# A two-layer adaptive FFN kernel: first stage by halves, one mask operation a block, weights staged at once, and a ring of five for the second layer's weights

## The chip, the core and the metric

The kernel runs on one core of a Trainium2 chip. The metric is the device time of one execution in microseconds, the median of three runs. The engines are TensorE (PE; its weight loads are PEld), VectorE (DVE), ScalarE (ACT), GpSimd (POOL) and SyncE (SP). Each runs its own instructions in order; they wait for each other by semaphores, which this kernel sets by hand. DMAs are issued by SP, ACT and POOL.

## What is computed

The input x is 32 sequences of 128 tokens of 128 features. Both layers add to x. The change touches the first layer up to its experts, and where the second layer's weights are staged. Cut to that:

```python
# layer 0, conditioning: prefix, postfix or cloze pooling by attention
scores = einsum(tanh(x @ W1 + b1), v)                      # 32 x 128
mask = l <= j (type 0), l >= j (type 1), l != j (type 2)   # per sequence
p = softmax(where(mask, scores, -1e30))                    # 128 x 128 a sequence
pooled = (p @ x) / count(mask)
# layer 0, FFN: router to 2 of 14 experts, and 2 shared experts
gates = softmax(pooled @ router_w);  top 2, renormalised
expert(h) = silu((h / rms(h) * rms_w) @ W1) @ W2           # 128 -> 256 -> 128
x = x + sum(gate * expert(pooled)) + shared experts(pooled)
# layer 1: x @ W[category] + b, router to 2 of 8 gated experts with biases
```

## The kernel before

**Stages.** x is kept whole in SBUF, 32 blocks (one a sequence) of 128 tokens. A *quarter* `q` is four blocks (`QB`), there are eight (`NQ`). A *group* `g` is 16 blocks, quarters 0 to 3 or 4 to 7. Up to about 28 us x is loaded and transposed, tanh and the scores are taken for all 32 blocks, and DVE finds each row's maximum by seven doubling steps from the left and the right. Then comes, for group 0 and after it for group 1:

- four quarters of attention: `exponent(q)` on PE adds the row maximum (four fp32 matmuls, L446) and two mask matmuls (L448, L449) in a PSUM bank; ACT takes exp; `pool_mm(q)` on PE (L458, fp32) sums; DVE divides into `pooled` (L1110 to L1113); ACT squares (`squares`, L745). DVE makes two mask tiles a block (L965, L967), two quarters ahead. In the same loop ACT (`split0`, L731, L732) and DVE (`split0`, L975, L978) split two experts' fp32 weights a quarter into high and low fp16 halves in `rec0`;
- ACT's square root (with a table load), DVE's normalise (L1126), high halves on ACT (L767), low halves on DVE (L1134), transposes on PE, logits;
- `route(0, g)` on DVE (L1047 to L1100), with `rank_mm` on PE. It ends in slot indices (L1083), the list of each tile's expert and the gate weights (L1100).

Behind the slot indices of group 0 POOL scatters the rows of that group to DRAM, and likewise for group 1.

**Shared experts.** From 115 us PE runs the up and down matmuls of the two shared experts in eight turns (L520 to L522, L537 to L539), ACT silu (L775), DVE the high and low halves of the hidden values (L1147, L1149) and the sum into x (L1155). In turn `k` ACT and DVE also split the second layer's weights of one expert and four category matrices (`split_w`, L782 to L786 and L1163 to L1168). A turn's first L1147 waits for the down matmuls of the turn before.

**Loads.** SP issues all of them in order: x, 16 experts through a ring of six (`RAWS`; slot free when DVE has split it), the zero fill of the DRAM rows behind the sixth, then the second layer's weights through a ring of two, first allowed when `s_rec0` is 16. From 178 us on the routed experts run tile by tile, with their records loaded by SP once all of `split_w` is done; then layer 1 in the same manner.

Of the kernel before, what the change touches and what calls it, by code (L numbers as in the profile page):

```python
# [18 lines left out]
ALU = mybir.AluOpType  # L19
ACT = mybir.ActivationFunctionType  # L20
AX = mybir.AxisListType
F32 = mybir.dt.float32
# [20 lines left out]
QB = 4  # L43
NQ = B // QB
# [19 lines left out]
RAWS = 6  # L64
RRING = 8

# [3 lines left out]
NCONST = C_VMASK + 2 * 4 * B  # L70
# [5 lines left out]
def constants():  # L76
# [5 lines left out]
    c[:, C_DELTA:C_DELTA + P] = p[:, None] - p[None, :]  # L82
# [5 lines left out]
    vm = c[:, C_VMASK:].reshape(P, 2, 4, B)  # L88
# [7 lines left out]
def build(nc, x, ptype, cat, cw1, cb1, cv, rtr0, rms, w1, w2, rms_s, w1s, w2s, cW, cb,  # L96
# [4 lines left out]
    with ExitStack() as ctx:  # L101
# [3 lines left out]
        def sem(name):  # L105
# [22 lines left out]
        raw1 = wr[:, :, :].rearrange("p a c -> p (a c)")[:, 0:2 * 2 * STG].bitcast(F32).rearrange(  # L128
            "p (s c) -> p s c", s=2)
# [13 lines left out]
        mk = hf[:, :, QB * P:2 * QB * P].bitcast(BF16).rearrange("p s (k c) -> p s k c", k=2)  # L143
        ys = sb("y_rows", [P, YRING, HALVES, D])
        raw0 = wr[:, :, :].rearrange("p a c -> p (a c)")[:, 0:RAWS * 4 * F].bitcast(F32).rearrange(
            "p (s c) -> p s c", s=RAWS)
# [12 lines left out]
        mx = rowr[0:B, 0:4, :, :].rearrange("p s h c -> p s (h c)").bitcast(F32)  # L159
        mrow = sb("row_max", [B, P])  # L160
# [7 lines left out]
        ptc, ptb = sb("ptype_col", [B, 1], I32), sb("ptype_all", [P, B], I32)  # L168
        catr = sb("cat_row", [1, B], I32)
        selc = sb("sel_col", [B, 4])  # L170
# [5 lines left out]
        rr = sb("rms_recip", [P, B])  # L176
        squares_out = hlo[:, 1, :].bitcast(F32)
        vrows, ssb = xt32[0:56, 2 * P:3 * P], xt32[0:B, 3 * P:4 * P]
# [35 lines left out]
        s_const = sem("s_const"); s_small = sem("s_small"); s_late = sem("s_late"); s_av = sem("s_av"); s_x = [sem(f"s_xin{q}") for q in range(NQ)]  # L214
        s_zero = sem("s_zero"); s_zfill = sem("s_zfill"); s_pads = sem("s_pads"); s_tab = sem("s_tab")
        s_dve = sem("s_dve"); s_ms = sem("s_ms"); s_act = sem("s_act")
        s_raw0 = [sem(f"s_raw0_{i}") for i in range(RAWS)]; s_rec0 = sem("s_rec0"); s_rec0hi = sem("s_rec0hi")
        s_raw1 = [sem(f"s_raw1_{i}") for i in range(2)]; s_rec1hi = sem("s_rec1hi"); s_rec1 = sem("s_rec1")
# [30 lines left out]
        def _(sp):  # L249
            sp.dma_start(cst[:, :], const).then_inc(s_const, 16)  # L250
            for q in range(2):
                sp.dma_start(xs[:, QB * q:QB * q + QB, 0:D],
                             x[QB * q:QB * q + QB].rearrange("b p d -> p b d")).then_inc(s_x[q], 16)
            sp.dma_start(cw1s[:, :], cw1).then_inc(s_small, 16)
            sp.dma_start(ptc[:, :], ptype.rearrange("(a o) -> a o", o=1)).then_inc(s_small, 16)
            sp.dma_start(ptb[:, :], ptype.rearrange("(o a) -> o a", o=1).broadcast_to([P, B])).then_inc(s_small, 16)
            for q in range(2, NQ):
                sp.dma_start(xs[:, QB * q:QB * q + QB, 0:D],
                             x[QB * q:QB * q + QB].rearrange("b p d -> p b d")).then_inc(s_x[q], 16)
            for e in range(E0):  # L260
# [3 lines left out]
                sp.dma_start(raw0[:, e % RAWS, 0:F], a).then_inc(s_raw0[e % RAWS], 16)  # L264
                sp.dma_start(raw0[:, e % RAWS, F:2 * F].rearrange("p (c n) -> p c n", c=FC),
                             b_.rearrange("(c p) n -> p c n", p=P)).then_inc(s_raw0[e % RAWS], 16)
                if e == RAWS - 1:
                    sp.wait_ge(s_zero, 1)
                    for g in range(G):
                        n = zeros.shape[1]  # L270
# [1023 lines left out]
```

## Time and profile before

| | us |
|---|---|
| median of 3 runs (549.92 to 551.23) | 550.53 |
| the profiled execution | 547.62 |
| its span, first to last instruction | 545.8 |
| DVE, PE, ACT, POOL busy | 390.5, 388.1, 249.6, 265.7 |
| first normalise, group 0 and group 1 | 52.74, 94.36 |
| first matmul of the shared experts | 115.18 |
| first tile's copy of layer 0 | 179.0 |

Times inside the execution are counted from the span's start. A timeline row has start, length, engine, line, operation, output from inputs with shapes, count, and in brackets the idle time before it and who ended it. A length holds the instruction's latency: the next one on the engine may start before it ends, so costs in a row of work are read from start to start. The page's line numbers are those of the kernel before.

### The profile page before, as it was taken

The numbers are of one execution on the slowest core, as the hardware profiler recorded it, in microseconds if no ns is written. First come the engines' busy times: TensorE is split into PE (matmuls) and PEld (weight loads), VectorE is DVE, ScalarE is ACT, GpSimd is POOL, SyncE is SP. The second block draws the span as 40 slices with busy tenths as digits, with TensorE's granted clock in tenths as the row PEclk, the third lists the DMA queues.
The fourth block names the chain that finished last, engine by engine and source line by source line (L and its number), as shares of the span: only waits on it lengthen the run. The fifth ranks groups of instructions, "written<-read, shape, count | busy, mean of one in ns | idle before, by whom it ended". The sixth has DMA issues, their size and how long they took to land.

```text
span 545.8 us, 12504 instructions
## 1 busy us (share of the span) xinstructions
PE 388.1 (71%) x4060; PEld 319.3 (58%) x4062; DVE 390.5 (72%) x1009; ACT 249.6 (46%) x612; POOL 265.7 (49%) x276
## 2 busy tenths in 40 slices
PE   6693495378776999899998928924999899991000
PEld 2272374335555888787885725723999799990000
DVE  3458786778887688767888678671988778888221
ACT  2266157244442666465654414412676576760000
POOL 6000047777760000067725777777772057724773
PEclk9856556569997999989996555556999999996555
DMA  9973013314443899979952118114899969944221
GB/s 241 400 278 115 1 38 105 120 52 123 146 141 112 263 310 329 343 221 339 349 181 73 55 53 304 50 54 150 269 337 332 327 231 334 357 137 127 83 83 54
DMA packets 108304, 103.94 MB, mean 190 GB/s; under 512 B 10256, under 2 KB 88160, under 8 KB 108256
## 3 DMA queue, kind: packets, MB, share of 16 engines
q1 hardware_dynamic: 42336, 58.17, 30.9%
q10 hardware_dynamic: 57408, 28.32, 17.6%
q0 software_dynamic: 8512, 16.85, 9.9%
q8 instruction: 24, 0.39, 0.3%
q14 instruction: 24, 0.20, 0.1%
HBM read 34.53 MB, written 32.51 MB: 123 GB/s over the span
## 4 chain that ended last, share of the span: by engine, by line
PE 47%; DVE 21%; issue 9%; ACT 6%; DMA 5%; POOL 5%; SPq 3%; ACTq 1%; POOLq 0%; DVEq 0%
POOL records L380 5%; PE ps L582 5%; PE ps L583 5%; PE ps L584 5%; PE ps L673 4%; DMA expert_out<-y_rows 3%; PE ps L598 3%; PE ps L561 3%; PE ps L600 3%; PE ps L599 3%; PE ps L446 2%; DVE hidden_hi L1197 2%; PE ps L419 2%; DVE y_rows L1211 2%; PE ps L458 2%
## 5 line engine op out<-in xcount | busy, mean ns | idle before, releaser
L367 POOL DMA_INDIRECT rows<-rows_hl,slot_index x128 | 131.6, 1028 | 103.1 <-DVE slot_index L1083 64.7
L380 POOL DMA_INDIRECT records<-expert_out,slot_index x96 | 92.4, 962 | 85.7 <-DMA expert_out<-y_rows 57.4
L803 ACT COPY xt<-ps 128x512 f16<-128x512 f16 x108 | 63.2, 589 | 66.4 <-PE ps L561 47.1
L380 POOL DMA_INDIRECT xT<-expert_out,slot_index x32 | 32.4, 1012 | 82.6 <-DMA expert_out<-y_rows 73.2
L561 PE MATMUL ps<-ident,row_ring 128*128 128x128 f16 x432 | 42.0, 223 | 12.9 <-issue 12.1
L582 PE MATMUL ps<-xt,record_ring 128*128 128x256 f16 x160 | 44.4, 277 | 3.8 <-ACT xt L803 3.2
L582 PE MATMUL ps<-xt,hT 128*128 128x256 f16 x152 | 42.1, 277 | 3.5 <-ACT xt L803 3.0
L583 PE MATMUL ps<-xt,record_ring 128*128 128x256 f16 x160 | 44.2, 276 | 0.0
L584 PE MATMUL ps<-xt,record_ring 128*128 128x256 f16 x160 | 44.2, 276 | 0.0
L1202 DVE TENSOR_TENSOR hidden_lo<-hidden,hidden_hi 128x512 f16<-128x512 f32 x60 | 41.8, 696 | 2.0
L561 PEld LDWEIGHTS ps<-ident,row_ring 128*128 128x128 f16 x432 | 33.3, 100 | 15.9 <-issue 12.2
L598 PE MATMUL ps<-record_ring,hidden_hi 128*128 128x128 f16 x224 | 41.7, 219 | 1.2 <-DVE y_rows L1211 1.1
L583 PE MATMUL ps<-xt,hT 128*128 128x256 f16 x152 | 42.1, 277 | 0.0
L584 PE MATMUL ps<-xt,hT 128*128 128x256 f16 x152 | 42.0, 276 | 0.0
L598 PE MATMUL ps<-hT,hidden_hi 128*128 128x128 f16 x208 | 38.9, 220 | 4.2 <-DVE hidden_lo L1204 2.6
L599 PE MATMUL ps<-record_ring,hidden_hi 128*128 128x128 f16 x224 | 41.7, 219 | 0.0
L600 PE MATMUL ps<-record_ring,hidden_lo 128*128 128x128 f16 x224 | 41.6, 219 | 0.0
L600 PE MATMUL ps<-hT,hidden_lo 128*128 128x128 f16 x208 | 38.8, 219 | 0.0
L599 PE MATMUL ps<-hT,hidden_hi 128*128 128x128 f16 x208 | 38.8, 219 | 0.0
L810 ACT ACTIVATE hidden<-ps 128x512 f32<-128x512 f32 x60 | 36.0, 600 | 5.9 <-PE ps L584 5.9
L1191 DVE SCALAR_TENSOR_TENSOR hidden<-ps,record_ring,hidden 128x256 f32<-128x256 f32 x48 | 20.9, 478 | 21.1 <-ACT hidden L814 21.1
L1238 DVE SCALAR_TENSOR_TENSOR x_rows<-records,gate_weights,x_rows 128x128 f32<-128x128 f32 x48 | 16.7, 347 | 26.1 <-DMA records<-expert_out,slot_index 26.0
(231 smaller groups left out, 1235.5 us busy)
## 6 DMA issues: line engine op xcount, KB each, us to landing
row_ring<-rows ACTq DMA_DIRECT2D x54, 256.0 KB, 4.3
expert_out<-y_rows ACTq DMA_DIRECT2D x54, 256.0 KB
record_ring<-records SPq DMA_DIRECT2D x24, 418.0 KB
hT<-records SPq DMA_DIRECT2D x24, 418.0 KB
record_ring<-records SPq DMA_DIRECT2D x32, 256.0 KB, 3.4
rows<-cond_w SPq DMA_DIRECT2D x2, 3840.0 KB, 17.5
hT<-records SPq DMA_DIRECT2D x28, 256.0 KB
record_ring<-in_L_ffn_w SPq DMA_DIRECT2D x28, 128.0 KB, 2.5
```

Source lines behind the costliest of these rows:

```text
L367: nc.gpsimd.indirect_dma_start(rows_d[g], bass.IndirectOffsetOnAxis(ap=idx[:, l, k, b:b + 1], axis=0), hl[:, b, :], None).then_inc(s_scat[ ...
L380: nc.gpsimd.indirect_dma_start(gathered(l, b)[:, k, :], None, y_d[g], bass.IndirectOffsetOnAxis(ap=idx[:, l, k, b:b + 1], axis=0)).then_in ...
L561: mm = pe.transpose(bank16(b)[:, (k * HALVES + h) * P:(k * HALVES + h + 1) * P], rowr[:, slot, h, k * D:k * D + D], ident16[:, :])
L582: pe.matmul(o, wh, xt[:, b, 0, :], start=True, stop=False, skip_group_check=True)
L583: pe.matmul(o, wh, xt[:, b, 1, :], start=False, stop=False, skip_group_check=True)
L584: mm = pe.matmul(o, wl, xt[:, b, 0, :], start=False, stop=True, skip_group_check=True)
L598: pe.matmul(o, hh4[:, slot % HRING, f:f + P], w2h, start=(c == 0), stop=False, skip_group_check=True)
L599: pe.matmul(o, hh4[:, slot % HRING, f:f + P], w2l, start=False, stop=False, skip_group_check=True)
L600: mm = pe.matmul(o, hlo4[:, slot % HRING, f:f + P], w2h, start=False, stop=(c == FC - 1 and l == 0), skip_group_check=True)
L803: nc.scalar.copy(xt[:, b, :, :].rearrange("p k s -> p (k s)"), bank16(b)[:, 0:2 * SLOTS]).then_inc(s["xt"], 1)
L810: nc.scalar.activation(hf[:, b, 0:FC * SLOTS], bank(2 + 2 * b), ACT.Silu, scale=INV).then_inc(s["silu"], 1)
L1202: v.tensor_tensor(hlo4[:, slot % HRING, 0:W], h32, hh4[:, slot % HRING, 0:W], ALU.subtract).then_inc(s["lo"], 1)
```

## The change

Row maximum: scores, maximum and selection are made for 16 sequences at a time (`scores(h)`, `row_max(h)`), the maximum by two scans; the result is kept as three bf16 parts in 96 rows, so that PE's broadcast is bf16. Masks: the sign of row minus column is compared with the type's code and scaled in one operation, and all eight quarters have their own tile (in `rec1`). Order: quarters 4 and 5 of the exponents are asked for ahead of group 0's transposes, and the weight splits are moved, on ACT behind group 0 and on DVE into group 1 and behind its route. Loads: all 16 experts have their own place; SP issues them in a row, the zero fill behind them, and the second layer's weights through five slots, three of them in `xT`, which is free when all low halves are written. The cut diff:

```diff
+RAWS1 = 5
-    c[:, C_DELTA:C_DELTA + P] = p[:, None] - p[None, :]
+    c[:, C_DELTA:C_DELTA + P] = np.sign(p[:, None] - p[None, :])
+        def raw1(e):
+            k = e % RAWS1
+            return raw1w[:, k, :] if k < 2 else xT[:, (k - 2) * STG:(k - 1) * STG]
 # SP
-                if e >= RAWS:
-                    sp.wait_ge(s_rec0, e - RAWS + 1)
-            sp.wait_ge(s_rec0, E0)
+            sp.wait_ge(s_rec0, 10)
             for e in range(E1):
-                if e >= 2:
-                    sp.wait_ge(s_rec1, e - 1)
+                if e == 2:
+                    sp.wait_ge(s_hlo, NQ)
+                if e >= RAWS1:
+                    sp.wait_ge(s_rec1, e - RAWS1 + 1)
 # PE
                 for j in range(QB):
-                    pe.matmul(o[:, j * P:j * P + P], ident[0:B, b:b + 1].broadcast_to([B, P]), mrow[:, :],
+                    pe.matmul(o[:, j * P:j * P + P], rowsel[0:96, r:r + 1].broadcast_to([96, P]), mparts[:, h, :],
                               start=(j == 0), stop=False, skip_group_check=True)
-                pe.matmul(o, identb[:, :], mk[:, q % 2, 0, :], start=False, stop=False, skip_group_check=True)
-                mm = pe.matmul(o, identb[:, :], mk[:, q % 2, 1, :], start=False, stop=True, skip_group_check=True)
+                mm = pe.matmul(o, identb[:, :], mk[:, q, :], start=False, stop=True, skip_group_check=True)
+            pe.wait_ge(s_tanh, 2)
+            pe.transpose(bank(3)[:, 0:56], vrows[:, :], ident[0:56, 0:56]).then_inc(s_vt, 1)
 # ACT
+            squares(3)
+            rms(0)
+            for q in range(4):
+                hidden_hi(q)
+            split0(0)
+            split0(1)
+            weights_exp(4)
+            weights_exp(5)
+            for i in range(2, 6):
+                split0(i)
+            route_act(0, 0)
+            for q in range(4, 8):
+                if q >= 6:
+                    weights_exp(q)
+                squares(q)
+                if q < 7:
+                    for i in range(6 + 4 * (q - 4), min(10 + 4 * (q - 4), E0)):
+                        split0(i)
+            act.wait_ge(s_rec0, E0)
 # DVE
-                    v.tensor_scalar(mk[:, q % 2, 0, j * P:j * P + P], deltab[:, :], selb[:, 3, b:b + 1], 0.0,
-                                    ALU.mult, ALU.max)
-                    ins = v.tensor_scalar(mk[:, q % 2, 1, j * P:j * P + P], identb[:, :], selb[:, 2, b:b + 1],
-                                          None, ALU.mult)
+                    ins = v.tensor_scalar(mk[:, q, j * P:j * P + P], deltab[:, :], selb[:, 3, b:b + 1], BIG,
+                                          ALU.is_equal, ALU.mult)
+                v.tensor_tensor_scan(left[:, 1:P + 1], scan, scan, LOW, ALU.max, ALU.max)
+                link(v.tensor_tensor_scan(right[:, P - 1::-1], scan[:, ::-1], scan[:, ::-1], LOW, ALU.max, ALU.max))
+            for g in range(G):
+                for q in range(q0, q0 + 4):
+                    pool_divide(q)
+                    if g == 0 and q == 0:
+                        for k in range(NQ // 2, NQ):
+                            masks(k)
+                    if g == 0 and q == 2:
+                        row_max(1)
+                        late_constants()
+                    if g >= 1:
+                        for k in range(3):
+                            split0(3 * (q - q0) + k)
+                rms_scale(g)
...
+                route(0, g)
+            for i in range(12, E0):
+                split0(i)
```

On PE, the first two exponents and the first pooling. Before (`row_max` is the fp32 maximum, `hidden` the masks or the exponentials):

```order
L446 MATMUL ps<-row_max,constants 128x128 [waits s_mk,s_max]
L446 MATMUL ps<-row_max,constants 128x128 x3
L448 MATMUL ps<-hidden,identb 128x512
L449 MATMUL ps<-hidden,identb 128x512
L446 MATMUL ps<-row_max,constants 128x128 [waits s_mk]
L446 MATMUL ps<-row_max,constants 128x128 x3
L448 MATMUL ps<-hidden,identb 128x512
L449 MATMUL ps<-hidden,identb 128x512
L458 MATMUL ps<-x_rows,hidden 128x129 [waits s_pt]
```

PE in the changed kernel, from the fourth exponent to the fourth pooling (L476 and L478 are an exponent, L433 the scores of half one, L442 their transpose, L487 pooling):

```order
L476 MATMUL ps<-row_max_parts,row_select 128x128 [waits s_pt,s_mk,s_max]
L476 MATMUL ps<-row_max_parts,row_select 128x128 x3
L478 MATMUL ps<-records,identb 128x512
L433 MATMUL ps<-hidden_hi,xt 16x128 [waits s_ssb,s_tanh,s_vsel]
L433 MATMUL ps<-hidden_hi,xt 16x128 x3
L487 MATMUL ps<-x_rows,hidden 128x129 [waits s_pooled,s_pt]
L487 MATMUL ps<-x_rows,hidden 128x129 x3
L442 MATMUL ps<-constants,row_ring 128x16 [waits s_sT,s_ssb]
L487 MATMUL ps<-x_rows,hidden 128x129 [waits s_pooled,s_pt]
```

One mask matmul is gone, and the second half's scores and their transpose stand between the poolings.

On DVE, from the end of group 1's route to the shared experts. Before (`small` and `gate_weights` end the route):

```order
L1099 SCALAR_TENSOR_TENSOR gate_weights<-small 128x16 [waits s_dve]
L1100 SCALAR_TENSOR_TENSOR gate_weights<-small 128x16
L1147 CAST hidden_hi<-hidden 128x1024 [waits s_sS,s_dve]
L1149 TENSOR_TENSOR hidden_lo<-hidden,hidden_hi 128x1024 [waits s_sHi]
L1147 CAST hidden_hi<-hidden 128x1024 [waits s_sS]
```

and in the changed kernel (`cond_w` holds the last six experts' fp32 weights):

```order
L1187 SCALAR_TENSOR_TENSOR gate_weights<-small 128x16
L1061 SCALAR_TENSOR_TENSOR records<-cond_w,vector_cols,records 128x256 [waits s_rec0hi,s_dve]
L1064 SCALAR_TENSOR_TENSOR records<-cond_w,records 128x2x128
L1061 SCALAR_TENSOR_TENSOR records<-cond_w,vector_cols,records 128x256 [waits s_rec0hi]
L1064 SCALAR_TENSOR_TENSOR records<-cond_w,records 128x2x128
L1061 SCALAR_TENSOR_TENSOR records<-cond_w,vector_cols,records 128x256 [waits s_rec0hi]
L1064 SCALAR_TENSOR_TENSOR records<-cond_w,records 128x2x128
L1061 SCALAR_TENSOR_TENSOR records<-cond_w,vector_cols,records 128x256 [waits s_rec0hi]
L1064 SCALAR_TENSOR_TENSOR records<-cond_w,records 128x2x128
L1256 CAST hidden_hi<-hidden 128x1024 [waits s_sS]
```

Four experts' low halves now stand between the route and the shared experts.

On ACT, in the changed kernel, ahead of and behind the exp of the route (L767; L807 are squares, L820 and L821 a weight split, L796 the exp of attention):

```order
L796 ACTIVATE hidden<-ps,scores_t 128x128 [waits s_pool,s_sT,s_arg]
L796 ACTIVATE hidden<-ps,scores_t 128x128 x3
L820 ACTIVATE records<-hT,vector_cols 128x256 [waits s_raw0_0]
...
L767 ACTIVATE expd<-diff_scaled 128x16x14 [waits s_diff0]
L768 ACTIVATE small<-small 128x16
L807 ACTIVATE hidden_lo,sum_sq<-xT 128x128 [waits s_ssq,s_pooled]
L807 ACTIVATE hidden_lo,sum_sq<-xT 128x128 x3
L820 ACTIVATE records<-record_ring,vector_cols 128x256 [waits s_raw0_1]
```

The squares of quarter 4 (L807, first after the route) wait for its division on DVE, and the splits and later exps are queued behind them.

## Rows read from the trace of the kernel before

**Rows 1.** Windows, 28 to 178 us: span, busy us (instructions) by engine, clock, DMA

```profile
28.00:178.00 150.00, 99.77 (x816) 74.73 (x817) 115.24 (x279) 70.09 (x187) 68.01 (x64) 0.69 0.35 110
```

**Rows 2.** Timeline of PE, scores, first exponent, mask and pooling

```profile
19.54 2.20 PE L428 MATMUL ps<-hidden_hi,xt 128*32 128x128 f32 x16
...
27.58 2.07 PE L446 MATMUL ps<-row_max,constants 32*128 32x128 f32 x8 [5.03 <-DVE row_max L1005]
...
32.95 0.64 PE L449 MATMUL ps<-hidden,identb 128*128 128x512 bf16 x1
33.38 1.93 PE L458 MATMUL ps<-x_rows,hidden 128*128 128x129 f32 x8
```

**Rows 3.** Timeline of DVE, masks, row maximum, division and one weight split

```profile
12.05 0.25 DVE L967 TENSOR_SCALAR hidden<-identb,sel_all 128x128 bf16<-128x128 bf16 x1
12.22 0.25 DVE L965 TENSOR_SCALAR hidden<-deltab,sel_all 128x128 bf16<-128x128 bf16 x1
...
21.78 0.28 DVE L985 COPY xt<-ps 32x128 f32<-32x128 f32 x1 [7.20 <-PE ps L428]
...
27.19 0.34 DVE L1005 SCALAR_TENSOR_TENSOR row_max<-row_ring,sel_col,row_max 32x128 f32<-32x128 f32 x1
...
35.34 0.16 DVE L1110 TENSOR_TENSOR pool_recip<-ps,count 128x4 f32<-128x4 f32 x1 [3.29 <-PE ps L458]
...
36.36 0.47 DVE L975 SCALAR_TENSOR_TENSOR records<-record_ring,vector_cols,records 128x256 f16<-128x256 f32 x1
...
37.09 0.47 DVE L975 SCALAR_TENSOR_TENSOR records<-record_ring,vector_cols,records 128x256 f16<-128x256 f32 x1
```

**Rows 4.** Timeline of DVE, first normalise of each group and last gate weight

```profile
52.74 1.29 DVE L1126 TENSOR_TENSOR xT<-xT,rms_recip 128x512 f32<-128x512 f32 x2
...
94.36 1.29 DVE L1126 TENSOR_TENSOR xT<-xT,rms_recip 128x512 f32<-128x512 f32 x2
...
118.16 0.17 DVE L1100 SCALAR_TENSOR_TENSOR gate_weights<-small 128x16 f32<-128x16 f32 x1
```

**Rows 5.** Timeline of ACT, exp, weight splits, last squares, table load

```profile
33.62 1.14 ACT L754 ACTIVATE hidden<-ps,scores_t 128x128 f32<-128x128 f32 x4 [0.37 <-PE ps L449]
34.63 0.53 ACT L731 ACTIVATE records<-record_ring,vector_cols 128x256 f16<-128x256 f32 x1
...
35.34 0.52 ACT L731 ACTIVATE records<-record_ring,vector_cols 128x256 f16<-128x256 f32 x1
...
49.62 0.31 ACT L745 ACTIVATE hidden_lo<-xT 128x128 f32<-128x128 f32 x1 [2.49 <-DVE xT L1113]
...
50.91 1.28 ACT L764 ACT_TABLE_LOAD   x1
```

**Rows 6.** Shared stage: chain at its start, first casts of turns, and waits

```profile
115.18 0.59 PE ps L520
...
119.12 0.80 DVE L1147 CAST hidden_hi<-hidden 128x1024 f16<-128x1024 f32 x1 [0.79 <-ACT hidden L775]
...
126.30 0.69 DVE L1147 CAST hidden_hi<-hidden 128x1024 f16<-128x1024 f32 x1 [1.48 <-PE ps L539]
...
133.14 0.83 DVE L1147 CAST hidden_hi<-hidden 128x1024 f16<-128x1024 f32 x1 [0.82 <-PE ps L539]
...
140.11 0.83 DVE L1147 CAST hidden_hi<-hidden 128x1024 f16<-128x1024 f32 x1 [0.82 <-PE ps L539]
...
168.61 0.69 DVE L1147 CAST hidden_hi<-hidden 128x1024 f16<-128x1024 f32 x1 [0.88 <-PE ps L539]
...
ACT records L782 <- DMA record_ring<-in_L_cond_W: 20.2, 6, 3.9
...
DVE hidden_hi L1147 <- PE ps L539: 6.5, 7, 1.5
```

**Rows 7.** Windows, the granted clock (after the engines) at the start and in attention

```profile
0.00:24.00 24.00, 16.93 (x66) 7.33 (x66) 8.27 (x44) 7.24 (x11) 9.37 (x20) 1.00 0.99 307
...
26.00:44.00 18.00, 16.09 (x61) 13.14 (x63) 12.02 (x56) 11.19 (x44) 0.00 (x0) 0.50 0.68 256
```

More of the change, by code:

```diff
@@ L403, in _, with scores, scores_T @@
             pe.wait_ge(s_const, 16)
+            def scores(h):
+                pe.wait_ge(s_vsel, 1)
+                pe.wait_ge(s_tanh, h + 1)
+                if h >= 1:
+                    pe.wait_ge(s_ssb, h)
+                for bb in range(4):
+                    at = (4 * h + bb) * B + HB * h
+                    mm = pe.matmul(bank(4)[0:HB, 0:P], vsel[:, at:at + HB], attn[:, h, bb * P:bb * P + P],
+                                   start=(bb == 0), stop=(bb == 3))
+                mm.then_inc(s_sc, 1)
+            def scores_T(h):
+                pe.wait_ge(s_ssb, h + 1)
+                if h >= 1:
+                    pe.wait_ge(s_sT, h)
+                pe.transpose(bank(5)[:, 0:HB], ssb[:, h, :], ident[0:HB, 0:HB]).then_inc(s_sTp, 1)
             for q in range(NQ + 1):
@@ new lines, in _ @@
+            hidden_T(0)
+            hidden_T(1)
+            pe.wait_ge(s_sT, 2)
+            logits(0)
+            hidden_T(2)
+            logits(1)
+            hidden_T(3)
+            logits(2)
+            logits(3)
+            pool_mm(4)
+            rank_mm(0, 0)
+            pool_mm(5)
+            exponent(6)
+            exponent(7)
+            pool_mm(6)
+            pool_mm(7)
+            pe.wait_ge(s_idx[0], 1)
+            for q in range(4, 7):
+                hidden_T(q)
+                if q >= 5:
+                    logits(q - 1)
@@ L509, in shared_up @@
+            hidden_T(7)
+            logits(6)
+            logits(7)
+            rank_mm(0, 1)
             def shared_up(k, j):
@@ L696, in _ @@
         def _(act):
-            chain = [0]
-            def link(ins):
-                chain[0] += 1
-                ins.then_inc(s_act, 1)
-                act.wait_ge(s_act, chain[0])
             def copy_xT(q):
@@ new lines, in _, with weights_exp @@
+                if q == 4:
+                    act.wait_ge(s_av, 16 * 8)
+                    tanh(0)
+            tanh(1)
+            def weights_exp(q):
+                act.wait_ge(s_arg, q + 1)
+                act.wait_ge(s_sT, q * QB // HB + 1)
+                if q >= 2:
+                    act.wait_ge(s_pool, q - 1)
+                for j in range(QB):
+                    b = QB * q + j
+                    ins = nc.scalar.activation(PT[:, q % 2, j * P:j * P + P], bank(6 + q % 2)[:, j * P:j * P + P],
+                                               ACT.Exp, bias=sT[:, b:b + 1], scale=-1.0)
+                ins.then_inc(s_pt, 1)
@@ L770, in shared_silu @@
+            rms(1)
+            for q in range(4, 8):
+                hidden_hi(q)
+            route_act(0, G - 1)
             def shared_silu(n):
```

435 lines of the change are left out of this document (214 added, 221 removed).

## The prediction

> **What bounds the kernel now.** I first looked at the part that the change touches, 28 to 178 us, in the windows view [rows 1]: attention, normalisation and routing of two groups of 16 sequences, one behind the other, to 118 us, then the two shared experts beside the split of the second layer's weights. No engine is full: DVE, the busiest, has 115.24 of 150 us. So chains of waits bound both stages. From 178 us on the code is unchanged; a gain ahead of it is a shift.
>
> The second view is the timeline by engine. In attention each quarter needs four fp32 broadcast matmuls of the row maximum, two mask matmuls, exp on ACT, the pooling matmul and the division on DVE; PE paces it [rows 2]. DVE then runs a chain that nothing in the change shortens: first normalise to last gate weight [rows 4]. In group one that is 94.36 to 118.16 and the 0.1 to the next start, 23.9 us. The first shared matmul follows at 115.18, behind the slot indices, and DVE's first cast at 119.12 [rows 6].
>
> In the shared stage the waits view shows two things [rows 6]: ACT waited 20.2 us for the second layer's weights, and DVE 6.5 us in seven places for the down-projection matmuls (L539). The first looks like the larger prize. But DVE's casts, the step that sets the pace, come 6.84 us apart (126.30 to 133.14) where the weights were there already, and 6.97 us apart (133.14 to 140.11) where ACT had waited. The period is a ring of its own: two casts and two subtractions, then the down matmuls, then the next cast. The DMA lies beside it.
>
> **The change, part by part, as a sum on the profiled run (547.62 us, span 545.8).** I walk forward and give my time for each landmark.
>
> *Start.* The x loads are issued earlier, by the two small loads that leave their queue. I count 0.3 us for it (0 to 1). PE gets the scores of half zero in the middle: half of the 16 matmuls of 2.20 us [rows 2], 1.1, and a small transpose, 0.2. Before, the second half of the scores, which waits for the second tanh, began at about 20.6 (19.54 + 1.1); now that tanh is done 1.0 later, at 21.6. The row maximum of half zero starts near 16.8, beside the remaining transposes. Before, maximum and selection took 21.78 to 27.5, 22 instructions at 0.26 [rows 3]. Now there are 13, two of them scans of 128 elements. The trace has no scan of this length; I bound one by 0.17, a mask instruction on 128 elements, and 0.65, one of the two operations of 512 columns in the normalise row [rows 4]. With eleven at 0.26 that is 3.2 to 4.2 us, and I take 3.7, nearer to the other 128-element steps. It ends at 20.5 and is hidden: the first exponent now waits for the second tanh (21.6) and the vector transpose, and starts at 21.8, not at 27.58.
>
> *Group zero's attention.* An exponent is four 128-column bf16 matmuls and one of 512. L449 is one of 512 columns, and the pooling starts 0.43 behind it (32.95 to 33.38) [rows 2]. So an exponent is some 0.86 at half clock in place of 2.07 + 2 x 0.43, and half of that at full clock. A mask instruction repeats every 0.17 (12.05, 12.22) [rows 3], so one instead of two a block removes 32 x 0.165 = 5.3 us from DVE. Masks 0 to 3 lie under the x loads. Masks 4 to 7, 16 x 0.165 = 2.6, now stand between the divisions of quarters zero and one. Division takes 1.02 (35.34 to 36.36) [rows 3]. With PE at full clock: exp of quarter zero at 22.5 (1.01 each [rows 5]), pooling ends 24.7 (half of 1.93, and its latency), division to 25.8, masks to 28.45, divisions one and two to 30.5, row maximum of half one to 34.3, late constants (eight instructions of few columns, which before ran under PE's first exponent; 2.1 at 0.26 each, and I take 1.35, since they are narrower) to 35.65, division three to 36.7. DVE never waits in this. The last square starts at 36.8; from there to the first normalise took 49.62 to 52.74 = 3.1 us, and the table load in it isn't taken away [rows 4, 5]. So normalise starts at **39.9, 12.8 earlier** than 52.74.
>
> *Group zero's route.* From normalise to the gates nothing changes: 23.9 as in group one, so it ends at 63.8. The logits come 10 us into it. DVE does nothing else in that time.
>
> *Group one: most is given back here.* PE and ACT can run quarters four and five under the route, but their two divisions wait for its end. ACT stands in the square of quarter four behind them, and everything is queued behind that. From 63.8: division and hand-over 1.1; square four 1.27; four weight splits on ACT at 0.71 [rows 5] 2.8; square five 1.27; four splits 2.8; exp six 1.1 (at 74.2); pooling at half clock 1.93; division 1.1; square six 1.27; two splits 1.4; exp seven 1.1; pooling 2.0; division 1.1; last square to normalise 3.1. The sum is 23.3, and 0.3 for hand-overs: normalise at 87.45, where before it stood at 94.36. The gain is down from 12.8 to **6.9 us**.
>
> *In front of the shared experts.* Route one ends 23.9 later, at 111.35. Then DVE splits four more experts, each 0.73 (36.36 to 37.09), 2.9 us; PE and ACT both wait for all sixteen. Before, these splits stood in the attention loops and PE started with the slot indices, 3.1 us ahead of the end of the route on DVE. So the first shared matmul starts at 114.3 instead of 115.18. **Gain left: 0.9 us.** This is the cover that is lost: 2.9 + 3.1 us moved from beside other work onto the path.
>
> *Ring of five.* Slots two to four are free once group one's low halves are written, and SP loads ahead; no DMA is left in ACT's way. The period stays 6.84, from the ring of DVE and PE above. From 119.12 to 168.61 are seven periods, 49.5 us; now 7.18 for the first (119.12 to 126.30) and 6 x 6.84, 48.2. **Gain 1.3 us.** The last down matmuls follow an idle PE as before, and SP's record loads follow the last split as before.
>
> *Loads and zero fill.* All first-layer weights are issued in a row and the zero fill behind them. They are long done when ACT needs them (46 us) and the scatter (60 us). Scatter starts 13 us earlier and isn't waited for by the first tiles in either kernel. I count nothing, and at most 1 us for contention with the small loads.
>
> Sum: -0.9 - 1.3 = **-2.2 us**, 545.4 for the profiled run. It stood 2.9 below the median of 550.53; on the median 548.3.
>
> **The clock, which the sum rests on.** The granted clock was full (2.4 GHz) until 24 us and half (1.2 GHz) from 26 to 44 us [rows 7]; between them PE stood idle for 5.03 us, up to the first exponent [rows 2]. Between 22 and 29.5 us PE now works about three quarters of the time, with no gap over 1 us, so I take full clock there. At half clock each pooling costs 0.9 more, an exponent 0.4, the scores of half one 0.9; walked again, the second pooling and the third are late and normalise starts at 43.6, not 39.9: 3.7 us later, all of it on the path. The Trainium skill ("TensorE: Matmul & The Clock Gate", Part 1: The HAM clock gate) says that the default state is throttled and that activity releases it. By that rule the busier PE would keep the full clock and the sum stand at 548.3; if the rule failed here it would be 552.0. The trace agrees in the one change that these rows hold: the clock fell behind an idle stretch.
>
> **Rivals.**
> 1. *Half clock in group zero's attention* (the slower side). Place: 22 to 29.5 us; it decides if the clock falls before the third pooling. [...] Against: the idle stretch of 5 us that brought it down is gone. Price 3.7: 548.3 + 3.7 = 552.0, slower than before.
> 2. *The shared stage was really bound by the weights.* If PE's down matmuls also start earlier, the period falls to DVE's own work: 3.8 for the casts and subtractions, 0.6 for the residual, 1.6 for the splits, 6.1 with hand-overs. Seven periods at 0.75 less: 5.2 more, 543. Against it: in the period without a DMA wait DVE still waited for L539.
> 3. *Overlap doesn't give back, since group one's order runs better* (squares and splits fall under the pooling of others, x arrives a full us earlier): 1.5 to 2.5 us more, 546.
> 4. *The order in group one costs more*: scans at the upper bound, small hand-overs in fifteen steps: 1.2 to 2.2 back, 549.5 to 550.5, no measurable change.
>
> **Chances.** The forecast (546.5 to 549.4, a third of a per cent and more faster) 0.46; rival 1 0.18; rival 2 0.05; rival 3 0.12; rival 4 0.19. About 0.2%, 1.1 us, is what a measurement of this kernel can tell from no change. Faster: forecast, rivals 2 and 3 less the edge, 0.60. Same: rival 4 and edges, 0.22. Slower: 0.18. For 8 in 10 the range takes in rivals 1, 3 and 4: 545.3 to 552.3.
>
> **What would show it.** In the new profile: granted clock full from 22 to 30 us; first normalise (DVE, xT from xT and rms_recip) near 40, and in group one near 87.5; ACT idle ahead of the square of quarter four until about 65; four pairs of record splits on DVE directly ahead of the first shared cast; no DMA among ACT's waits in the shared stage and casts still 6.8 us apart; from the last pair's cast to the end 377 us as before (545.8 - 168.61). Wrong would make it: DVE idle between 25 and 36 us, a scan over 0.6 us, a cast period under 6.6, or a tile stage that changes its length.

## The result, and the profile after

The changed kernel is slower, not faster: 551.79 us median of 20 runs (547.93 to 554.67) against 548.60 median of 20 runs of the kernel before (544.79 to 551.23). The ratio is 1.0054, 95% interval [1.0032, 1.0077]. Two more comparisons (below) gave 1.0028 [0.9999, 1.0057] and 1.0051 [1.0026, 1.0077]. Weighted together they are 1.0046, some 2.5 us. The forecast was 548.3, 2.2 us faster, in a range of 545.3 to 552.3. That range counts from the 550.53 of the first three runs; against the 548.60 of the twenty it would end at 550.4. So 551.79 lies inside it only by the higher start, and the sign is wrong either way. The profiled execution took 551.46 us, its span is 549.5.

The windows view of the changed kernel, 28 to 178 us, answers to [rows 1]:

```profile
28.00:178.00 150.00, 79.47 (x756) 59.28 (x756) 111.87 (x256) 66.67 (x181) 71.86 (x64) 0.70 0.36 122
```

PE lost 20 us of work, DVE 3.4, ACT 3.4, and the stretch as a whole did not get shorter. So I go along the chain. First ACT's timeline at the start:

```profile
0.74 0.42 ACTq L770 DMA_DIRECT2D ptype_all<-in_itok_B  x1
1.20 0.97 ACTq L772 DMA_DIRECT2D ptype_col<-in_itok_B  x2
...
6.53 1.28 ACT L761 ACT_TABLE_LOAD   x1 [6.53 <-issue]
8.22 0.58 ACT L761 COPY xT<-ps 128x512 f32<-128x512 f32 x1 [0.41 <-PE ps L450]
...
22.89 0.69 ACT L779 ACTIVATE hidden_hi<-ps,b_rep 128x512 f32<-128x512 f32 x1 [1.14 <-PE ps L458]
```

and the waits of the first 12 us:

```profile
PE ps L450 <- DMA x_rows<-in_x: 7.1, 1, 7.1
```

The same three in the kernel before:

```profile
4.71 1.28 ACT L707 ACT_TABLE_LOAD   x1 [4.71 <-issue]
6.26 0.58 ACT L707 COPY xT<-ps 128x512 f32<-128x512 f32 x1 [0.27 <-PE ps L411]
...
PE ps L411 <- DMA x_rows<-in_x: 5.1, 1, 5.1
```

All of it is now 1.8 to 2.0 us late, and the second tanh (L779) begins at 22.89. The small loads of the patient types, two on SP's queue before and three now, went to the head of ACT's, ahead of the table load. Then DVE's timeline, from the scores of half zero to the shared experts:

```profile
18.92 0.28 DVE L1071 COPY row_ring<-ps 16x128 f32<-16x128 f32 x1 [4.23 <-PE ps L433]
19.24 0.41 DVE L1073 TENSOR_TENSOR_SCAN row_ring<-row_ring 16x128 f32<-16x128 f32 x1
19.58 0.39 DVE L1074 TENSOR_TENSOR_SCAN row_ring<-row_ring 16x128 f32<-16x128 f32 x1
...
27.48 0.16 DVE L1194 TENSOR_TENSOR pool_recip<-ps,count 128x4 f32<-128x4 f32 x1 [2.78 <-PE ps L487]
...
42.75 0.69 DVE L1211 TENSOR_TENSOR xT<-xT,rms_recip 128x512 f32<-128x512 f32 x1
...
66.69 0.16 DVE L1194 TENSOR_TENSOR pool_recip<-ps,count 128x4 f32<-128x4 f32 x1
...
79.09 0.16 DVE L1194 TENSOR_TENSOR pool_recip<-ps,count 128x4 f32<-128x4 f32 x1 [5.92 <-PE ps L487]
...
86.11 0.16 DVE L1194 TENSOR_TENSOR pool_recip<-ps,count 128x4 f32<-128x4 f32 x1 [3.72 <-PE ps L487]
...
90.46 0.69 DVE L1211 TENSOR_TENSOR xT<-xT,rms_recip 128x512 f32<-128x512 f32 x1
...
114.20 0.17 DVE L1187 SCALAR_TENSOR_TENSOR gate_weights<-small 128x16 f32<-128x16 f32 x1
114.41 0.48 DVE L1061 SCALAR_TENSOR_TENSOR records<-cond_w,vector_cols,records 128x256 f16<-128x256 f32 x1
...
121.39 0.69 DVE L1256 CAST hidden_hi<-hidden 128x1024 f16<-128x1024 f32 x1 [3.97 <-ACT hidden L864]
...
128.62 0.69 DVE L1256 CAST hidden_hi<-hidden 128x1024 f16<-128x1024 f32 x1 [1.48 <-PE ps L601]
...
170.02 0.69 DVE L1256 CAST hidden_hi<-hidden 128x1024 f16<-128x1024 f32 x1 [0.88 <-PE ps L601]
```

A scan takes 0.3 to 0.4 from start to start. The normalises stand at 42.75 and 90.46 (52.74 and 94.36 in [rows 4]), so of 10 us gained 3.9 are left. The four experts' splits follow the last gate weight, and PE's timeline shows who waits for them:

```profile
117.47 0.61 PE L582 MATMUL ps<-hT,records 128*128 128x512 f16 x1 [9.79 <-DVE records L1064]
```

That is 2.3 us later than the 115.18 of [rows 6]. The waits of 118 to 182 us have no DMA among ACT's any more, and DVE's is the same as before:

```profile
ACT hidden L864 <- DVE hidden_lo L1258: 21.9, 6, 3.7
...
DVE hidden_hi L1256 <- PE ps L601: 6.6, 7, 1.5
```

### The profile page after: what moved, and what is told of

Its sections match the earlier page's. It is cut to its first block, busy times and chain, and to the rows that moved or that the text cites. A ratio compares the mean times of both kernels' runs of the same rounds, so it can differ in the third digit from the quotient of the medians.

```text
span 549.5 us, 12409 instructions
## 1 busy us (share of the span) xinstructions
PE 370.5 (67%) x4023; PEld 306.2 (56%) x4023; DVE 387.9 (71%) x980; ACT 249.2 (45%) x614; POOL 268.9 (49%) x277
## 4 chain that ended last, share of the span: by engine, by line
PE 48%; DVE 22%; issue 10%; ACT 7%; DMA 6%; POOL 5%; ACTq 1%; POOLq 0%; DVEq 0%; SPq 0%
POOL records L400 5%; PE ps L644 5%; PE ps L645 5%; PE ps L646 5%; DMA expert_out<-y_rows 4%; PE ps L735 4%; PE ps L660 3%; PE ps L662 3%; PE ps L661 3%; PE ps L623 3%; DVE hidden_hi L1256 2%; DVE hidden_lo L1258 2%; DVE hidden_hi L1306 2%; PE ps L599 2%; DVE y_rows L1320 2%
## 5 line engine op out<-in xcount | busy, mean ns | idle before, releaser
L387 POOL DMA_INDIRECT rows<-rows_hl,slot_index x128 | 134.8, 1053 | 96.8 <-DVE slot_index L1170 58.6
L644 PE MATMUL ps<-xt,record_ring 128*128 128x256 f16 x160 | 45.0, 281 | 4.9 <-ACT xt L893 4.1
L645 PE MATMUL ps<-xt,record_ring 128*128 128x256 f16 x160 | 44.8, 280 | 0.0
L646 PE MATMUL ps<-xt,record_ring 128*128 128x256 f16 x160 | 44.7, 279 | 0.0
L644 PE MATMUL ps<-xt,hT 128*128 128x256 f16 x152 | 41.5, 273 | 2.6 <-ACT xt L893 2.2
L646 PE MATMUL ps<-xt,hT 128*128 128x256 f16 x152 | 41.4, 273 | 0.0
L645 PE MATMUL ps<-xt,hT 128*128 128x256 f16 x152 | 41.4, 273 | 0.0
L1313 DVE SCALAR_TENSOR_TENSOR hidden_lo<-hidden,hidden_hi 128x512 f16<-128x512 f32 x48 | 33.9, 706 | 1.7
```

Source lines behind the costliest of these rows:

```text
L387: nc.gpsimd.indirect_dma_start(rows_d[g], bass.IndirectOffsetOnAxis(ap=idx[:, l, k, b:b + 1], axis=0), hl[:, b, :], None).then_inc(s_scat[ ...
L644: pe.matmul(o, wh, xt[:, b, 0, :], start=True, stop=False, skip_group_check=True)
L645: pe.matmul(o, wh, xt[:, b, 1, :], start=False, stop=False, skip_group_check=True)
L646: mm = pe.matmul(o, wl, xt[:, b, 0, :], start=False, stop=True, skip_group_check=True)
```

## How much of a profile is chance

Both kernels were profiled three times in all.

> The changed kernel once more, nothing edited. It tells which landmarks of its first profile are the program's and which are chance. Landmarks there: first x copy on ACT 8.22 us (6.26 in the kernel before), first normalise 42.75, second 90.46, first shared matmul 117.47, last pair's first cast 171.9, and 377.6 from there to the end (375.3 in the kernel before). Theory A (late start is the program's): the first x copy comes at 8.0 to 8.4 again and the time is 0.3 to 0.8% over the kernel before. Theory B (chance in the DMA queues): it comes anywhere from 6.3 to 8.3. For the tile stage I expect chance: the stretch from the last pair's cast to the end lies between 375 and 379, not always above that of the kernel before.

> The changed kernel a third time, nothing edited, to bring its time against the kernel before and its tile stage nearer than chance. First two: ratio 1.0054 [1.0032, 1.0077] and 1.0028 [0.9999, 1.0057]; last pair's cast to the end 377.6 and 374.3 us, second normalise 90.46 and 88.75. Theory A (late start and lost cover, less the ring's gain, are all there is): ratio 1.001 to 1.006, tile stage anywhere from 374 to 379, first normalise 41 to 43.

> The kernel before once more, nothing edited, for a second profile. It tells how much of each landmark is chance. First profile: first x copy 6.26 us, first normalise 52.74, first shared matmul 115.18, last pair's first cast 170.5, 375.3 from there to the end. In five profiles of the changed kernel and its variants that last stretch was 374.3 to 378.5 (mean 376.8). Theory A (the tile stage varies by chance in both): 374 to 379 here. Rival B (the change has made the tile stage 1.5 us longer): 374 to 376 again.

> The kernel before a third time, nothing edited, for its profile. First two: first normalise 52.74 and 51.04, first shared matmul 115.18 and 113.49, casts from first to last pair 51.4 and 53.0, the rest 375.3 and 376.2. Theory A: casts 51.4 to 54, since the ring of two has the loads of the weights close behind it and chance decides whether they are late; tile stage 374 to 379.

Landmarks in us, first, second and third profile. The *last cast* is the sixteenth and last of the shared experts' casts to the high half (L1147, in the changed kernel L1256); the expectations call it the last pair's. What runs from it to the end I call the tile stage.

| | kernel before | changed kernel |
|---|---|---|
| first x copy on ACT | 6.26, 6.18, 6.32 | 8.22, 8.12, 8.27 |
| second tanh begins | 19.94, 19.17, 19.46 | 22.89, 21.97, 22.87 |
| first normalise | 52.74, 51.04, 51.34 | 42.75, 41.04, 42.75 |
| second normalise | 94.36, 92.68, 92.96 | 90.46, 88.75, 90.45 |
| first shared matmul | 115.18, 113.49, 113.77 | 117.47, 115.79, 117.48 |
| first cast, last cast | 119.1, 170.5; 117.4, 170.4; 117.7, 170.1 | 121.4, 171.9; 119.7, 170.4; 121.4, 172.0 |
| last cast to the end | 375.3, 376.2, 376.8 | 377.6, 374.3, 377.5 |
| span | 545.8, 546.6, 546.9 | 549.5, 544.7, 549.5 |

Timed again, the kernel before stood at 0.9979 [0.9936, 1.0021] and 1.0039 [1.0009, 1.0070] of itself, so a single ratio of this kernel holds 0.2 to 0.4% of chance. The changed kernel was over 1 all three times (548.69 and 549.80 us in the later two), though one of the intervals reaches 1. The third comparison and the retiming at 1.0039 were made together: 549.80 against 548.86 us, only 0.2% apart. That the change gives no gain is clear; that it costs as much as 0.5% is less so.

Three things follow. The late first copy is the program's, not chance: three times 1.9 to 2.0 us. The profile that I reckoned from was itself an unlucky one, with its first normalise 1.4 to 1.7 us behind the other two. Some 0.9 of that lies behind its second tanh: 32.8 us from there to the normalise, against 31.9 in the other two, and the granted clock from 40 to 44 us was 0.50 in it and 1.00 in them. And the tile stage, unchanged in code, varies by 3 us (by 7, 372.9 to 379.8, with the variants below); on the means it is 376.1 before and 376.5 after, so no part of the result is seen there, and one of 1 us could hide in it.

The means also give the account by stages: first normalise 9.5 us earlier, second 3.4 earlier, first shared matmul 2.8 *later*, last cast 1.1 later, end 1.5 later. The times say 2.5; the 1.0 between them is within the scatter of the tile stage, and I could not bring it closer.

## The start: three small loads

```diff
             for q in range(NQ):
-                if q == 1:
+                if q == 2:
                     sp.dma_start(cw1s[:, :], cw1).then_inc(s_small, 16)
+                    for h in range(2):
+                        sp.dma_start(ptc[:, h:h + 1], ptype[HB * h:HB * h + HB].rearrange("(a o) -> a o", o=1)).then_inc(s_pt0, 16)
+                    sp.dma_start(ptb[:, :], ptype.rearrange("(o a) -> o a", o=1).broadcast_to([P, B])).then_inc(s_pt0, 16)
...
-            act.dma_start(ptb[:, :], ptype.rearrange("(o a) -> o a", o=1).broadcast_to([P, B])).then_inc(s_pt0, 16)
-            for h in range(2):
-                act.dma_start(ptc[:, h:h + 1], ptype[HB * h:HB * h + HB].rearrange("(a o) -> a o", o=1)).then_inc(s_pt0, 16)
```

> The three small loads of the patient types go back from ACT's queue to SP's, behind two x loads and the load of cond_w1, as in the kernel before; all else as changed. Theory A (these three loads, issued by ACT ahead of its table load, hold up the start: the table load began at 6.53 and not 4.71, and the first x load landed at 7.1 and not 5.1): first x copy on ACT at 6.3 to 6.8, first normalise 1.5 to 2.8 earlier (40 to 41.3), the whole 1.5 to 2.8 us faster than the changed kernel, so level with the kernel before. Rival B (GpSimd's ten small loads, which now start 1.6 us earlier, hold up the x load): table load of ACT earlier by 1.4, but first x copy still at 8 and no gain. Rival C (the start's lateness is hidden later): first copy early, end unchanged.

In the next, GpSimd's large memset stands ahead of its ten small loads again:

```diff
+            nc.gpsimd.memset(zeros[:, :], 0.0).then_inc(s_zero, 1)
             nc.gpsimd.memset(mx[:, :, :], LOW).then_inc(s_pads, 1)
```

> As the run before it, and GpSimd's large memset goes back ahead of its small loads too, so that these start at 4.6 and not 3.0. Theory A: no more than 0.3 us beyond the run with the SP loads alone. Rival B (GpSimd's loads are the cause): this one brings the 1.5 to 2.8 us, the run with the SP loads alone does not. It may also cost: vector transpose and zero fill wait for GpSimd's loads and memset; the transpose started at 23.7 behind the second tanh, its loads landed some 14 us in, so I expect no cost.

ACT's timeline with the three loads on SP:

```profile
4.65 1.28 ACT L764 ACT_TABLE_LOAD   x1 [4.65 <-issue]
6.45 0.59 ACT L764 COPY xT<-ps 128x512 f32<-128x512 f32 x1 [0.51 <-PE ps L453]
```

In its waits the first x load is there at 5.3 us again, not 7.1, and so are the constants, SP's very first load, which DVE waits for (first line the changed kernel, then the loads on SP):

```profile
DVE ident L1022 <- DMA constants<-in_constants: 5.4, 1, 5.4
...
DVE ident L1022 <- DMA constants<-in_constants: 4.3, 1, 4.3
PE ps L453 <- DMA x_rows<-in_x: 5.3, 1, 5.3
```

So the place of the three loads is the cause of the late table load. The edit also puts the load of cond_w1 behind the second x load instead of the first, and that part was not tried alone. The constants are issued ahead of both and came late too, which speaks for the three loads as the cause of the late x as well; how they hold up another queue's load stays open. GpSimd's order adds 0.1 (first copy at 6.34), so rival B is out. The second tanh came at 21.09 and 21.24 and the first normalise at 40.96 and 40.30, as theory A wanted. The whole is less clear: 548.35 us (ratio 1.0013 [0.9987, 1.0039]) and 549.38 (1.0012 [0.9983, 1.0042]) beside 548.69 (1.0028) of the unedited kernel on the same chip. The sign fits, the size is within chance; that the gain reaches the end is not shown by the times.

The clock is in these profiles too. From the second tanh to the first normalise the changed kernel takes 19.86, 19.07 and 19.88 us. The second profile starts 0.9 us earlier as a whole; inside this stretch what sets it apart is the granted clock of TensorE. Windows of the first:

```profile
24.00:26.00 2.00, 1.21 (x12) 0.76 (x11) 0.64 (x4) 1.46 (x6) 0.00 (x0) 1.00 0.77 233
26.00:28.00 2.00, 2.00 (x13) 1.94 (x13) 0.45 (x3) 0.71 (x3) 0.00 (x0) 0.54 0.94 289
28.00:30.00 2.00, 2.00 (x14) 1.87 (x13) 2.00 (x11) 1.38 (x9) 0.00 (x0) 0.60 1.02 404
30.00:32.00 2.00, 2.00 (x18) 1.48 (x16) 1.93 (x11) 0.92 (x4) 0.00 (x0) 1.00 1.02 411
```

and of the second:

```profile
24.00:26.00 2.00, 1.21 (x13) 1.17 (x13) 0.00 (x0) 1.80 (x7) 0.00 (x0) 1.00 0.87 262
26.00:28.00 2.00, 2.00 (x21) 1.67 (x19) 1.92 (x9) 0.85 (x6) 0.00 (x0) 1.00 0.98 337
28.00:30.00 2.00, 1.23 (x11) 0.90 (x10) 1.96 (x13) 1.45 (x8) 0.00 (x0) 1.00 1.02 407
```

The same program, with the same 1.1 to 1.2 us of PE work in each 2 us ahead of it, fell to half clock (1.2 GHz) for about 4 us in one execution and kept the full one (2.4 GHz) in another. The price is 0.8 us. The eight edited kernels, here and below, fall on the same two lengths: 19.06 or 19.07 us in the three where the clock stayed full, 19.87 to 20.00 us in the five where it fell.

## The lost cover: four splits on the path

```diff
                     if g >= 1:
-                        for k in range(3):
-                            split0(3 * (q - q0) + k)
+                        for i in ((0, 1, 2), (3, 4, 5, 6, 7, 8), (9, 10, 11, 12, 13), (14, 15))[q - q0]:
+                            split0(i)
-            for i in range(12, E0):
-                split0(i)
```

> The four expert splits that DVE does behind group one's route move into its idle time ahead of the divisions of quarters six (5.92 us idle) and seven (3.72 us idle): 3, 6, 5 and 2 splits behind the four divisions in place of 3, 3, 3, 3 and 4. Theory A (the splits and the 3.2 us tail of the route stand on the path to the shared experts): first shared matmul at about 111.3 and not 117.5, first cast at 115.2 and not 121.4, 6 us off the whole, so 545.5 to 546.5 against 551.8 and about 0.5% faster than the kernel before. Rival B (the shared stage then waits for something else, the weights' loads above all, or the tile stage for GpSimd's scatter): first matmul at 111.3 but the last pair's cast no more than 3 us earlier.

PE's timeline:

```profile
111.45 0.58 PE L582 MATMUL ps<-hT,records 128*128 128x512 f16 x1 [3.54 <-DVE slot_index L1170]
```

The normalise of group one stayed (90.67), the first shared matmul came 6.0 us earlier, the first cast at 115.4, the last at 166.1 and not at 171.9. It took 542.68 us, 6.0 less than the unedited kernel on the same chip; ratio to the kernel before 0.9912 [0.9882, 0.9941]. Theory A holds in place and size, and rival B is out: nothing behind the shared experts' start had set its own time. One place in DVE's order decides the sign of the whole change.

## The ring of five

```diff
-RAWS1 = 5
+RAWS1 = 2
```

> The changed kernel with a staging ring of two in place of five for the second layer's weights. Casts from first to last pair took 51.4 us in the kernel before (ring of two) and 50.5 to 50.9 with five. Theory A (the down-projection ring of PE and DVE sets the pace, the DMA lies beside it): 51.2 to 51.6, the whole 0.5 to 1 us slower than the changed kernel's 548.7 to 551.8, not to be told from it. Rival B (with five, the weights no longer bound, so much more was gained and lost elsewhere): 53 or more.

The casts of the shared stage (first and last start) with a ring of two:

```profile
L1256 DVE CAST hidden_hi<-hidden x16: 685/694/835, 121.4 to 175.4; 128x1024 f16<-128x1024 f32 x16
```

and ACT's wait in it:

```profile
ACT records L871 <- DMA record_ring<-in_L_cond_W: 20.0, 6, 4.6
```

54.0 us and not the 51.2 to 51.6 that I expected, against 50.5 to 50.7 with five: rival B. The time, 553.74 us, is 1.0096 [1.0061, 1.0131] of the kernel before, where five gave 1.0046. So the ring of five is worth about 0.5% here, some 3 us, with the chance of two ratios in it; the profile says 3.4. It is what keeps the change near the kernel before. Why two slots cost 3.4 us in this kernel and only 1.7 in the kernel before (52.3 on the mean) no run shows. In the kernel before the stage took 51.4, 53.0 and 52.4 us by the table. In my one profile the stage was at its shortest (51.4), and a stage bound by loads looked like one bound by DVE and PE.

## ACT's order in group one

```diff
             route_act(0, 0)
-            for q in range(4, 8):
-                if q >= 6:
-                    weights_exp(q)
-                squares(q)
-                if q < 7:
-                    for i in range(6 + 4 * (q - 4), min(10 + 4 * (q - 4), E0)):
-                        split0(i)
+            for i in range(6, 14):
+                split0(i)
+            squares(4)
+            weights_exp(6)
+            squares(5)
+            weights_exp(7)
+            split0(14)
+            split0(15)
+            squares(6)
+            squares(7)
```

> Only ACT's order changes: the eight weight splits six to thirteen go into its idle time under group zero's route (8.96 us idle there), and the exponents of quarters six and seven follow the squares of four and five at once. DVE's order stays as changed, four splits trail. Theory A (group one's chain is long since ACT stands in 5.7 us of splits ahead of exponent six and in 1.4 ahead of seven, and DVE waits 5.92 and 3.72 us for the poolings behind them): from the end of route zero to the second normalise 15 to 17 us instead of 23.8, so normalise at 81 to 84, shared matmul at 109 to 111, 7 to 8.5 us off the whole: about 542. Rival B (the poolings at half clock and DVE's own work set the chain): 21 us or more.

The next has this and a new order on DVE: the divisions of quarters four and five directly behind each other, then the splits around the rest of the group:

```diff
                     if g >= 1:
-                        for k in range(3):
-                            split0(3 * (q - q0) + k)
+                        for i in ((), (0, 1, 2, 3), (4, 5), (6, 7, 8, 9, 10, 11))[q - q0]:
+                            split0(i)
...
                 hidden_lo(q0 + 3)
+                if g == 1:
+                    split0(12)
                 copy_hT(q0 + 2)
+                if g == 1:
+                    split0(13)
                 copy_hT(q0 + 3)
...
                 rb = rank_bank(l)
+                if l == 0 and g == 1:
+                    split0(14)
+                    split0(15)
                 dve.wait_ge(s_rank[l], g + 1)
...
-            for i in range(12, E0):
-                split0(i)
```

> ACT's order as in the run before; DVE divides quarters four and five at once behind route zero, then 4, 2 and 6 splits around the divisions of six and seven, and one split ahead of each of the last two copies of the hidden rows and two ahead of the rank's wait, in DVE's idle time there (0.60, 1.19 and 1.65 us). None trails. Theory A (the two costs that I named, ACT's order and the lost cover, are separate and add up): normalise at 82 to 84, first shared matmul at 103 to 105 and not 117.5, first cast at 107 to 109, 12 to 14 us off the whole: 536 to 538, 2% faster than the kernel before. Rival B (behind the shared stage something sets its own time, such as GpSimd's scatter of group one, or loads of weights that now come too late): first cast early, but the first tile's x copy (180.4) less than 8 us earlier.

DVE's timeline in the kernel with ACT's order alone:

```profile
66.50 0.16 DVE L1197 TENSOR_TENSOR pool_recip<-ps,count 128x4 f32<-128x4 f32 x1
...
76.11 0.16 DVE L1197 TENSOR_TENSOR pool_recip<-ps,count 128x4 f32<-128x4 f32 x1
...
80.45 1.29 DVE L1214 TENSOR_TENSOR xT<-xT,rms_recip 128x512 f32<-128x512 f32 x2
```

Division of quarter four to normalise is 13.95 us instead of 23.77, less than the 15 to 17 that I expected, with the same work on every engine. No division waits for PE any more. The first shared matmul is at 107.48 and the time 541.38 us, ratio 0.9850 [0.9809, 0.9891]. With DVE's order too, PE starts at

```profile
100.47 0.59 PE L582 MATMUL ps<-hT,records 128*128 128x512 f16 x1 [3.59 <-DVE slot_index L1176]
```

and the kernel takes 533.38 us, ratio 0.9705 [0.9667, 0.9742], 3.0% faster than the kernel before. The two costs add up, and theory A's 12 to 14 us was too small: this kernel lies 15.3 us below the lowest median of the changed kernel (548.69, on another chip). The first matmul is 17.0 us earlier: 10.9 at the normalise (79.60; 1.35 of it an earlier first normalise) and 6.1 of cover. The first tile's copy is at 162.82 instead of 180.41, so rival B is out here too.

## All together, and an idle PE filled

The first of these two is the kernel of 533.38 us with the three loads on SP. The second has besides, with `keep_busy(n)` for n matmuls of 512 columns that nobody reads:

```diff
+            keep_busy(16)
             pe.wait_ge(s_idx[0], 1)
...
             rank_mm(0, 1)
+            keep_busy(6)
```

> ACT's order and DVE's splits as in the fastest run so far (533.4 us), and the three small loads of the patient types on SP again. Theory A (the late start is carried to the end, whatever follows): first x copy at 6.4 and not 8.2, first normalise 40.3 to 41 and not 41.4 to 43, 0.5 to 1.5 us off the whole: 532 to 533. Rival (the order of the small loads makes no difference to the end): 533.4 within 0.5.

> The kernel before this one with 16 more matmuls of 512 columns on PE ahead of group one's hidden transposes (PE idle for 8.77 us there) and 6 ahead of the shared experts (idle 3.59 us); their results are not read. Granted clock was half from 76 to 104 us. Theory A (the idle stretches let the clock fall, and the work put into them gives it back): full clock from about 78 on, transposes of a quarter 0.5 and not 1.0, first shared matmul 1.5 to 2.5 us earlier after the second normalise than its 20.87, and first cast 2.6 and not 3.9 behind it: 2.5 to 3.5 us off the whole, 529 to 530.5. Rival B (the clock stays at half, or falls again during the rank's wait): no gain, up to 0.5 us lost where a filling matmul is still in the way.

The first took 530.12 us, ratio 0.9693 [0.9665, 0.9722], the fastest of all and below the 532 to 533 expected; the first x copy is at 6.32, but against 0.9705 the loads' own gain is within chance. The second took 531.55 us, 0.9715 [0.9678, 0.9751], not the 529 to 530.5 of theory A: nothing gained. Its PE timeline shows why the first filling did nothing:

```profile
70.21 3.62 PE L566 MATMUL ps<-records,identb 128*128 128x512 bf16 x16
79.40 0.91 PE L514 MATMUL ps<-ident,rows_hl 128*128 128x128 f16 x7 [5.58 <-issue]
```

and its windows:

```profile
72.00:76.00 4.00, 1.82 (x9) 0.62 (x7) 4.00 (x12) 2.77 (x10) 3.08 (x4) 1.00 0.15 51
76.00:80.00 4.00, 0.60 (x7) 0.63 (x7) 3.60 (x9) 1.50 (x4) 3.08 (x4) 0.58 0.57 169
80.00:84.00 4.00, 2.56 (x33) 2.25 (x32) 4.00 (x8) 2.46 (x3) 3.08 (x4) 0.50 0.47 143
```

The clock was full already when the filling began, so it ran in 3.62 us and not in the 6.9 (16 at 0.43, half clock) that I had laid out, and behind the idle 5.58 us the clock was down again (0.58, then 0.50). From the second normalise to the first shared matmul it is 20.85 us with the filling and 21.07 without. The second filling did put the shared experts' first matmuls at full clock, and the first cast came 3.2 instead of 4.0 us behind them. That is too little to be seen in the time, and its tile stage was the longest profiled (379.8, against 372.9 in the kernel without it).

## Why the prediction was wrong, point by point

- **Start: failed, with the wrong sign.** "The x loads are issued earlier, by the two small loads that leave their queue. I count 0.3 us for it" looked only at the queue that the loads left. It put the cost at the queue that they went to at nothing. At the head of ACT's they cost 1.9 us of the first x copy. The second tanh began at 22.0 to 22.9, not at 20.9; with the loads back on SP at 21.1 and 21.2. The row maximum itself took 3.7 us, as forecast (18.92 to 22.61).
- **Group zero's attention: right but for the clock.** From the tanh to the first normalise I had 19.0 us; measured are 19.1 at full clock and 19.9 where it fell. Rival 1 came true in two of three profiles, at a price of 0.8 and not 3.7: the clock was back after some 4 us. That its 552.0 lies next to the 551.79 measured is luck. The sign that I had named for it, DVE idle between 25 and 36 us, came as a wait of 2.78 us for the first pooling, up to 27.48; with the clock full it was 2.23, up to 26.02, so most of it is the late start. The rule that I had set beside it, that activity releases the throttle (the Trainium skill, "TensorE: Matmul & The Clock Gate", Part 1: The HAM clock gate), is borne out by one of the three profiles for the whole stretch, and by the other two only from 30 us on. Start and clock together put the first normalise at 42.2 (mean), 2.3 later than 39.9. This is the largest mis-sized step, and 1.7 of it is the start's.
- **Group zero's route and group one: right.** 47.55 us from first to second normalise was forecast, 47.71 measured in all three, down to ACT's wait for the division behind the route. Rivals 3 and 4 had nothing to do.
- **In front of the shared experts: right.** 26.85 forecast from the second normalise to the first shared matmul, 27.0 measured; the lost cover is 6.0 to 6.2 us, also when undone.
- **The reference of the sum: 1.0 us off.** The landmarks of before came from one profile, whose first normalise (52.74) lies 1.0 above the mean of three (51.7), while my landmarks of after were walked forward from work alone.
- **Ring of five: wrong mechanism, size too small.** "The DMA lies beside it" fails. On the means the stage went from 52.3 to 50.6 us, 1.7 and not 1.3, and undone in the changed kernel it costs 3.4. With five, DVE and PE do set the period, as forecast: 48.63 us from first to last pair, 48.2 forecast. So rival 2, at 0.05, was true in that the weights did bind, and not in its price: the period did not fall to DVE's own 6.1.
- **Tile stage: unchanged on the mean**, but 374.3 to 377.6 from profile to profile. That alone is more than the gain that I forecast, and one profile of each kernel could not have shown such a gain.

The sum of -2.2, and +2.3 for start and clock, +1.0 for the reference, +0.3 for group one and the cover, -0.4 for the ring and +0.4 in the tile stage, is +1.4; the profiles' means say +1.5. These terms are differences of the same profiles, so that they close is arithmetic and no proof of a cause. A net of 0.4% stood on terms of 10 us against each other. The missed start took most of it, but not all: with the loads back on SP the kernel stood at 1.0013 [0.9987, 1.0039], level with the kernel before and not faster. And 0.60 for faster was more than such a net can carry.

## What to carry to other kernels

When a DMA moves from one queue to another, cost it at both: what it frees there, and what it stands ahead of here, table load included. When work is moved off one chain, follow where each piece lands: here the weight splits were moved out of group zero's way, four of DVE's onto the one spot where DVE alone was on the path, and ten of ACT's onto group one's chain, though ACT sat idle for 9 us just ahead of it. The same work in another order is 3% faster than the kernel before. And before a sum of a few tenths of a per cent is made against one profile, know how far two profiles of the same kernel lie apart.

## What the runs showed of the hardware that I had not expected

With three small loads at the head of ACT's queue not only ACT was held up (0.42 to 0.49 us each, table load 6.53 instead of 4.71); the first x load, issued by SP 1.2 us in as before, also landed some 2 us later (PE waited until 7.1 instead of 5.1, and until 5.3 with the loads moved back). The granted clock fell at 26 us in two executions of a program and stayed full in a third, with the same work on PE ahead of it. And filling an idle stretch of PE with a fixed number of matmuls doesn't fill it where the clock is already full: the 16 ran in half the time.
